# Attention's first sequence in an order of its own, and the next expert layer's first tokens inside attention

### What does this kernel compute?

```python
B, T, E = 8, 512, 256                      # 8 sequences of 512 tokens
x = x + 0.5 * L0_ffn(layernorm(x))         # 16 experts, top 4, and a shared expert
x = x + L0_attn(layernorm(x))              # causal attention
x = x + 0.5 * L0_ffn(layernorm(x))         # the same expert layer, same weights
x = x + 0.5 * L1_ffn(layernorm(x))         # LoRA mixture
x = x + L1_attn(layernorm(x))              # projection, rotation, tanh, group norm
x = x + 0.5 * L1_ffn(layernorm(x))

def L0_attn(x):                            # 16 heads of 16
    q, k, v = rope(x @ Wq.T + bq), rope(x @ Wk.T + bk), x @ Wv.T + bv
    w = softmax(where(causal, -inf, q @ k.T * 16 ** -0.5))
    return (w @ v) @ Wo.T + bo

def L0_ffn(x):
    shared = silu_and_mul(x @ shared_gate_up.T) @ shared_down.T * sigmoid(x @ sgate.T)
    return shared + sum(coef[e] * (silu_and_mul(x @ w13[e].T) @ w2[e].T) for e in top4(x))
```

### What was edited?

The first sequence gets a function `first_batch` on PE, ACT and DVE ahead of the slots. It uses seven banks in place of one, has the rotation's input of the keys in memory of its own, and leaves the third pieces to DVE. The slots now begin at -4. SP writes queries and keys of the first sequence, then reads both. The bias of the residual is added to the first sequence in slot 1. Statistics of the first two sequences and normalisation of the first, for the second expert layer, move into attention's slot 33 (`first_tokens`). Most of the shared expert's up weights are loaded in slot 29, the rest after attention.

```diff
+        def first_tokens(v, L):
+            for b in range(2):
+                if L:
+                    need(v, at["x"], 2 * (b + 1))
+                ffn_stats(v, L, b)
+            if L:
+                need(v, at["xt"], B * KT)
+            ffn_normal(v, L, 0)
...
-            for b in range(2):
-                ffn_stats(v, L, b)
-            ffn_normal(v, L, 0)
+            if L == 0:
+                first_tokens(v, L)
...
-        FIRST = -8
+        FIRST = -4
...
+        FIRST_QK, FIRST_XV = (bank[1], bank[2], bank[3], bank[4]), (bank[0], bank[6])
+
+        def raw_of(n, side):
+            return PT[:, 0, 0:2 * T].rearrange("p (o t) -> p o t", t=T) if n == 0 and side else raw
...
+            def first_batch():                                     # PE
+                need(t, s["xn"], TILES)
+                for k in range(KT):
+                    for j in range(TILES):
+                        m = t.transpose(FIRST_XV[k][:, j * P:(j + 1) * P], xn[:, j, k * P:(k + 1) * P], ident[:, :])
+                    m.then_inc(s["xt"], 1)
+                need(t, s["xnT"], KT)
+                for i in range(4):
+                    for k in range(KT):
+                        m = t.matmul(FIRST_QK[i][:, :], wqkv[:, k, i * P:(i + 1) * P], xnT[:, k, :], start=(k == 0), stop=(k == KT - 1))
+                    m.then_inc(s["qk"], 1)
+                for i in range(2):                                 # values, into FIRST_XV
...
+            first_batch()
+            value_bias()
             for c in range(FIRST, GROUPS + SL):
-                if c == FIRST + 1:
-                    value_bias()
                 slot(c)
...
+            def first_batch():                                     # ACT
+                for k in range(KT):                                # copies of the transposes
...
+                for i in range(4):
+                    need(a, s["qk"], i + 1)
+                    a.activation(raw_of(0, i // 2)[:, i % 2, :], FIRST_QK[i][:, :], ACT.Identity, bias=bqk[:, i:i + 1]).then_inc(s["qkb"], 1)
+                for i in range(2):                                 # copies of the values
...
+                for side in range(2):
+                    for o in range(2):
+                        first_piece(0, side, o)
+                    for o in range(2):
+                        second_piece(0, side, o)
...
+            def last_piece(n, side, o):                            # DVE
+                need(v, s["p1"], 2 * (2 * n + side) + o + 1)
+                v.tensor_tensor(piece[side][:, 2, o, :], turned[side][:, o, :], piece[side][:, 1, o, :], ALU.subtract).then_inc(s["p2"], 2)
+
+            def first_batch():                                     # each of these for o in range(2):
+                # sines(0, 0, o); cosines(0, 0, o); rope(0, 0, o); sines(0, 1, o); cosines(0, 1, o)
+                # rest(0, 0, o); rope(0, 1, o); last_piece(0, 0, o); rest(0, 1, o); last_piece(0, 1, o)
...
-            for n in range(3):
+            spread(0, 0)
+            spread(0, 1)
+            for j in range(TILES):
+                normal(0, j)
+            for n in (1, 2):
                 spread(n, 0)
                 spread(n, 1)
             v.wait_ge(s_w["turns"], 32)
+            first_batch()
...
             for c in range(FIRST, GROUPS + SL):
                 slot(c)
+                if c == GROUPS + 1:
+                    first_tokens(v, 1)
...
+            for side in range(2):                                  # SP
+                write(0, side)
+            for side in range(2):
+                read(0, side)
             for c in range(FIRST, GROUPS):
...
+                if c == GROUPS - SL + 1:
+                    need(sp, s["rope"], 4 * B)
+                    need(sp, s["pv"], TILES * (GROUPS - SL))
+                    load_up(sp, 0, SHARED0, SHARED_END)
+                    load_up(sp, 1, VV_END, SHARED_END)
...
             sp.wait_ge(done["at"], 1)
+            load_up(sp, 1, SHARED0, VV_END)
             load_ffn(sp, 0)                                        # now ws2 alone
```

More of the change, by code:

```diff
@@ L794, in moe_tensor @@
                 ffn_turn(t, L, 1, k)
-            t.wait_ge(s_w["shared"], 48 * (L + 1))
+            t.wait_ge(s_w["shared"], 16 * (4 + 5 * L))
             for si in range(EARLY):
@@ L1124, in project_out @@
                 m.then_inc(s["wo"], 1)
+            def first_batch():
[10 more added lines that the diff above has]
+                for i in range(2):
+                    for j in range(2):
+                        for k in range(KT):
+                            m = t.matmul(FIRST_XV[i][:, j * E:(j + 1) * E], xnT[:, k, (2 * i + j) * P:(2 * i + j + 1) * P],
+                                         wqkv[:, k, 2 * E:3 * E], start=(k == 0), stop=(k == KT - 1))
+                    m.then_inc(s["v"], 1)
             def slot(c):
                 g = c % SL
-                last, near, far = batch_of(c, -1), batch_of(c, 1), batch_of(c, 2)
+                last, near, far = batch_of(c, -1), batch_of(c, 1) if c >= 0 else None, batch_of(c, 2)
                 for r in range(NS):
@@ L1221, in exponentials @@
                              scale=float(D) ** -0.5).then_inc(s["pexp"], 1)
+            def first_batch():
+                for k in range(KT):
+                    need(a, s["xt"], k + 1)
+                    dst = xnT[:, k, :].rearrange("p (h t o) -> p h o t", h=2, o=2)
+                    src = FIRST_XV[k][:, :].rearrange("p (h o t) -> p h o t", h=2, o=2)
+                    for hf in range(2):
+                        ins = a.activation(dst[:, hf], src[:, hf], ACT.Copy)
+                    ins.then_inc(s["xnT"], 1)
+                for i in range(4):
+                    need(a, s["qk"], i + 1)
+                    a.activation(raw_of(0, i // 2)[:, i % 2, :], FIRST_QK[i][:, :], ACT.Identity, bias=bqk[:, i:i + 1]).then_inc(s["qkb"], 1)
+                for i in range(2):
+                    need(a, s["v"], i + 1)
+                    a.activation(VV[0][:, 2 * i:2 * i + 2, :, 0:D], FIRST_XV[i][:, :].rearrange("p (n h d) -> p n h d", h=H, d=D), ACT.Copy)\
+                     .then_inc(s["vb"], 1)
+                for side in range(2):
[3 more added lines that the diff above has]
+                        second_piece(0, side, o)
             def slot(c):
                 g = c % SL
-                last, near, far = batch_of(c, -1), batch_of(c, 1), batch_of(c, 2)
+                last, near, far = batch_of(c, -1), batch_of(c, 1) if c >= 0 else None, batch_of(c, 2)
                 for r in range(NS):
@@ L1283, in sines @@
                 need(v, s["p2"], 4 * (u - 1))
-                v.tensor_tensor(turned[side][:, o:o + 1, :], raw[:, 1 - o:2 - o, :], sine, ALU.mult).then_inc(s["by_sin"], 1)
+                v.tensor_tensor(turned[side][:, o:o + 1, :], raw_of(n, side)[:, 1 - o:2 - o, :], sine, ALU.mult).then_inc(s["by_sin"], 1)
             def cosines(n, side, o):
@@ L1288, in cosines @@
                 need(v, s["by_sin"], 2 * u + 2)
-                v.tensor_tensor(raw[:, o:o + 1, :], raw[:, o:o + 1, :], cosine, ALU.mult).then_inc(s["by_cos"], 1)
+                half = raw_of(n, side)[:, o:o + 1, :]
+                v.tensor_tensor(half, half, cosine, ALU.mult).then_inc(s["by_cos"], 1)
             def rope(n, side, o):
@@ L1294, in rope @@
                 half = turned[side][:, o, :]
-                v.tensor_tensor(half, raw[:, o, :], half, ALU.add if o else ALU.subtract).then_inc(s["rope"], 1)
+                v.tensor_tensor(half, raw_of(n, side)[:, o, :], half, ALU.add if o else ALU.subtract).then_inc(s["rope"], 1)
             def rest(n, side, o):
@@ L1367, in slot @@
                     split_maxima(c + LEAD)
-            for n in range(3):
+            def last_piece(n, side, o):
+                need(v, s["p1"], 2 * (2 * n + side) + o + 1)
+                v.tensor_tensor(piece[side][:, 2, o, :], turned[side][:, o, :], piece[side][:, 1, o, :], ALU.subtract).then_inc(s["p2"], 2)
+            def first_batch():
+                for o in range(2):
+                    sines(0, 0, o)
+                for o in range(2):
+                    cosines(0, 0, o)
+                for o in range(2):
+                    rope(0, 0, o)
+                for o in range(2):
+                    sines(0, 1, o)
+                for o in range(2):
+                    cosines(0, 1, o)
+                for o in range(2):
+                    rest(0, 0, o)
+                for o in range(2):
+                    rope(0, 1, o)
+                for o in range(2):
+                    last_piece(0, 0, o)
+                for o in range(2):
+                    rest(0, 1, o)
+                for o in range(2):
+                    last_piece(0, 1, o)
+            spread(0, 0)
[3 more added lines that the diff above has]
+            for n in (1, 2):
                 spread(n, 0)
@@ L1372, in attn_vector @@
             v.wait_ge(s_w["turns"], 32)
+            first_batch()
```

(29 more changed lines are left out.)

### What does the profiler show before the change?

One profiled execution on the slowest core, in us unless ns is written; L12 is line 12 of the kernel. 1 busy time (PEld: TensorE's weight loads), 2 busy tenths in 40 slices (PEclk: granted clock), 3 DMA queues, 4 the chain that ended last, 5 costly groups with the idle time before them and its releaser, 6 DMA issues. The chain is left out here.

```text
span 2181.8 us, 39606 instructions
## 1 busy us (share of the span) xinstructions
PE 2002.1 (92%) x10172; PEld 1298.6 (60%) x10173; DVE 1190.1 (55%) x3444; ACT 918.1 (42%) x2097; POOL 712.1 (33%) x828
## 2 busy tenths in 40 slices
PE   6899999999897599999999799999999999868896
PEld 4555777777553245555555455567777775456674
DVE  5542333333476477777776355333333336658885
ACT  1111333333374256666665311133333336636553
POOL 4777333333401211111110077753333440011110
PEclk9999999999999689999999799999999999979998
DMA  9623333333263333333330352233333335400000
GB/s 315 204 103 123 111 109 109 109 109 109 91 184 95 116 117 118 118 118 117 116 97 25 139 159 106 108 128 109 109 109 107 111 97 175 138 0 11 20 20 30
DMA packets 122860, 239.32 MB, mean 110 GB/s; under 512 B 21527, under 2 KB 88471, under 8 KB 120343
## 3 DMA queue, kind: packets, MB, share of 16 engines
q1 hardware_dynamic: 94102, 159.70, 24.4%
q0 software_dynamic: 27648, 77.89, 9.5%
q10 hardware_dynamic: 992, 0.27, 0.1%
HBM read 127.95 MB, written 109.45 MB: 109 GB/s over the span
## 5 line engine op out<-in xcount | busy, mean ns | idle before, releaser
L774 POOL DMA_INDIRECT choices_out<-work x288 | 276.1, 959 | 436.0 <-DVE work L729 426.5
L657 PE MATMUL bank<-w,work 128*128 x1152 | 388.5, 460 | 1.1 <-ACT work L693 1.1
L674 PE MATMUL bank<-w,work 88*128 x1152 | 296.0, 379 | 0.0
L1306 DVE TENSOR_REDUCE work<-bank 128x1 f32<-128x384 f32 (+3 forms) x352 | 220.7, 637 | 109.0 <-PE bank L1048 108.3
L1219 ACT ACTIVATE work<-bank 128x512 f32<-128x512 f32 (+1 forms) x352 | 192.7, 555 | 161.2 <-PE bank L1080 158.0
L657 PEld LDWEIGHTS bank<-w,work 128*128 128x128 f32 x1152 | 195.7, 190 | 62.8 <-issue 1.6
L343 PE MATMUL bank<-work,w 128*128 128x512 f32 x440 | 206.2, 620 | 1.5 <-ACT work L408 0.8
L674 PEld LDWEIGHTS bank<-w,work 88*128 88x128 f32 x1152 | 195.6, 190 | 15.8
L693 ACT ACTIVATE work<-bank 128x256 f32<-128x256 f32 x288 | 110.4, 383 | 217.2 <-PE bank L642 198.3
L358 PE MATMUL bank<-ws,work 128*128 128x256 f32 (+1 forms) x768 | 193.8, 398 | 6.4 <-DVE work L606 6.4
L729 DVE COPY work<-bank 128x256 f32<-128x256 f32 x288 | 122.2, 424 | 122.7 <-PE bank L674 122.7
(11 more groups left out here) (238 smaller groups left out, 3320.2 us busy)
## 6 DMA issues: line engine op xcount, KB each, us to landing
work<-slots_in SPq DMA_DIRECT2D x288, 136.0 KB
work<-choices_out SPq DMA_DIRECT2D x64, 512.0 KB, 4.0
pieces<-work SPq DMA_DIRECT2D x96, 256.0 KB, 3.7
w<-pieces SPq DMA_DIRECT2D x64, 384.0 KB
w<-in_w SPq DMA_DIRECT2D x2, 5632.0 KB
w<-in_w SPq DMA_DIRECT2D x2, 2816.0 KB
choices_out<-work POOLq DMA_INDIRECT x288
X<-in_L_attn_x SPq DMA_DIRECT2D x8, 512.0 KB, 9.7
```

The lines of the kernel that those rows point to most:

```text
L657: m = t.matmul(bank[2 + r % 2][:, 0:2 * I], xT[:, r % 2, k * P:(k + 1) * P], w13[:, k, bass.ds(expert[r] * (2 * I), 2 * I)], start=(k == 0 ...
L674: m = t.matmul(bank[6 + h][:, 0:E], hT[:, h, c * P:(c + 1) * P], w2[0:HK, c, bass.ds(expert[r - 2] * E, E)], start=(c == 0), stop=(c == 1))
L774: g.indirect_dma_start(YT[:, :], bass.IndirectOffsetOnAxis(yidx[:, (r - 2) % UNROLL:(r - 2) % UNROLL + 1], 0), ys[:, q, :], None).then_inc ...
L1306: v.tensor_reduce(nmx[:, n, hs[0]:hs[0] + len(hs)], max_bank(m, r)[:, 0:len(hs) * w].rearrange("p (h k) -> p h k", k=w), AX_X, ALU.max, ne ...
```

### What were the times without the change?

| | |
|---|---|
| time, median of 3 runs | 2184.93 us (2184.49 to 2185.77) |
| the profiled execution's own time | 2183.65 us |
| its span | 2181.8 us |
| PE busy | 2002.1 us (92%) |
| DVE busy | 1190.1 us (55%) |
| ACT busy | 918.1 us (42%) |
| POOL busy | 712.1 us (33%) |
| PE busy, 726 to 749 us | 10.29 of 23 us, granted clock 0.57 |
| PE busy, 749 to 772 us | 15.84 of 23 us, granted clock 0.72 |
| PE busy, 1235 to 1240 us | 0 of 5 us |
| DMA, 1240 to 1255 us | 401 to 433 GB/s |

### What was predicted before the run?

Nothing overlaps between phases, so each opening's time until its dense work counts: 2184.9 - 14 (attention's opening) - 5 (next layer's first tokens) = 2165.9 us. Predicted 2166 us, 2160 to 2173 in eight of ten cases.

### What happened to the run time?

The edit saved 0.91% of the run time.

| | before | after |
|---|---|---|
| time, median | 2185.18 us (2184.49 to 2185.77, 4 runs) | 2165.51 us (2164.53 to 2167.84, 4 runs) |
| ratio | | 0.9909 [0.9897, 0.9922] |
| the profiled execution's own time | 2183.65 us | 2167.84 us |
| its span | 2181.8 us | 2166.0 us |
| PE busy | 2002.1 us | 1994.5 us |

The kernel is 19.7 us faster. The two profiled executions differ by less, 15.8 us: the one of before was quicker than all four timed ones of its kernel, the one of after is the slowest of its four.

The account below looks back on a forecast made before the run.

Parts of the forecast that it names:

- the opening: Attention's start, first sequence's serial chain up to the first scores: 14 us earlier, the keys' read landing near 735.
- the boundary: Attention's end to next expert layer: 5 us of first tokens' statistics and normalisation go into DVE's 7.23 us wait.
- the keys' read-back: Attention's opening: the keys' read lands after 9.8 us plus about 1 for sharing with the queries' read, near 735.
- the rest of the opening's chain: First sequence: transposes near 691.5, q and k projected by about 704, v by 708, query pieces at 713.5, key pieces 717.
- Issuing both writes ahead of both reads: Attention's opening: the keys' write no longer stands behind the queries' read and lands near 724.5.
- the weights moved into attention: Weight load inside attention: only keeps the load from becoming the new wait, removes none.
- The way to the other side: Moved load or statistics delay attention's last groups, and half clock gives back everything: 2186 us; chance of slower 0.02.
- The feared half clock: Attention's earlier, denser opening runs at half clock all through, 3.75 us a projection; part of the 2186 us case.

### Why the prediction came out right in its sum, and where its terms missed

**The main cause** is that attention's first sequence is ready sooner: its first scores run 52.6 us behind the previous phase's closing copy in place of 63.0. With this part of the change alone the kernel took 2172.3 us, 14.7 under the 2186.95 of before on the same chip (interval 8.1 to 17.1), and its first scores ran at 52.4. The second cause is the start of the next expert layer, 7.5 us from closing copy to dense matmuls in place of 14.0; with this part alone the kernel took 2180.3 us, 6.6 under (3.5 to 8.1). The two add to 21.3 us, where the whole change measured 19.7 (2185.18 to 2165.51).

**Forecast: 2166 us (2160 to 2173); measured 2165.5.** The forecast gave 14 us to the opening and 5 to the boundary. The traces show 10.4 and 6.5. The sum, 16.9, is 2.8 us short of the timed 19.7. That rest stands in no stage of the two profiled executions, which differ by only 15.8 us, and what it is isn't shown. So the near hit of 0.5 us is partly luck: one term was 3.6 us too large, the other 1.5 too small, and the rest came from outside both.

**The mis-sized term: the keys' read-back.** The forecast took 9.8 us, the time of one read alone, plus about 1 for sharing with the queries' read. In the trace the queries' read is issued from 721.10 on, the keys' from 724.29 on, and the first scores run at 739.84: 18.7 us after the first issue and 15.6 after the keys' own, in place of 10.8. The keys' read was issued 37.0 us behind the closing copy, 1.3 earlier than the 38.3 forecast, so that 3.4 us of the 4.8 remain. Windows show that sharing wasn't nearly free (length, then busy us of PE, PEld, DVE, ACT and POOL, the granted clock, DMA share and GB/s). The kernel after, while the writes run and then the reads alone:

```profile
717.00:721.00 4.00, 2.23 (x8) 1.44 (x8) 0.54 (x2) 0.88 (x3) 0.00 (x0) 0.50 1.02 341
...
729.00:733.00 4.00, 0.91 (x2) 0.00 (x0) 1.29 (x2) 0.69 (x1) 0.00 (x0) 0.83 0.74 205
733.00:737.00 4.00, 0.00 (x0) 0.00 (x0) 0.00 (x0) 0.00 (x0) 0.00 (x0) 0.60 0.76 213
```

The kernel before, with the keys' read alone:

```profile
742.00:748.00 6.00, 0.00 (x0) 0.00 (x0) 0.00 (x0) 0.00 (x0) 0.00 (x0) 0.56 0.73 224
```

The kernel that projects the first sequence's queries and keys through one bank again, with only reads left:

```profile
734.00:738.00 4.00, 0.00 (x0) 0.00 (x0) 1.16 (x2) 0.00 (x0) 0.00 (x0) 0.94 0.74 266
```

While the writes run, all DMA engines are busy and move 341 GB/s. While only the two reads are left the share is 0.74 to 0.76 and they move 205 to 213 GB/s, no more than the 224 GB/s at a share of 0.73 that the one read moved. So a second read adds no rate, and twice the bytes take nearly twice the time; whether the two ran side by side or one behind the other these windows don't tell. Each read has 24 rows (every fourth of 96). The Trainium skill, page "DMA: Bandwidth & Descriptors", section "Why a DMA increments its semaphore by 16 and not by 1", says that a copy runs on the largest number of engines, up to 16, that divides the slowest dimension of both its sides; for 24 rows that is 12 of 16. The traces agree with their shares, 0.73 with one read and 0.74 to 0.76 with two. That is not the whole limit: at the same share of 0.74 the last window above moved 266 GB/s. What sets the rate at that share stays open, and reads cut in another way weren't tried.

**Right: the rest of the opening's chain.** Forecast were transposes 5.4 us and a first write 27.4 us behind the closing copy; measured were 5.3 and 25.7, against 33.0 in the kernel before. Projecting through one bank with one rotation input again costs 4.7 of these 7.3 us, and making the third pieces on GpSimd again costs 1.9, each in one trace; the remaining 0.7 wasn't tried alone. How much of the 4.7 reaches the first scores is open: in that execution they came only 1.5 us later. Issuing both writes ahead of both reads was named as well: with the queries read back before the keys are written, the first scores came 4.8 us later and the kernel took 2171.5 us, 15.5 under before in place of 19.7 (the two intervals, 12.7 to 19.9 and 17.0 to 22.5, overlap).

**Right, a little small: the boundary.** The forecast took only DVE's 5 us between closing copy and PE's first transposes. They went into the 7.2 us in which DVE waited for the last projection, as the forecast said. Another 1.5 us came from TensorE's clock, which the forecast left out. Before, it was granted 0.50 while PE did its first transposes and logits, after 6.0 us with no matmul at all; now PE goes on 0.97 us after its last work and is granted more. One window of each kernel, before and after:

```profile
1240.00:1245.00 5.00, 4.24 (x19) 3.87 (x20) 4.69 (x21) 1.19 (x2) 1.67 (x4) 0.50 1.08 401
```

```profile
1226.00:1230.00 4.00, 3.20 (x22) 2.96 (x22) 3.96 (x16) 1.09 (x2) 1.33 (x2) 0.84 0.76 236
```

The logits before and after:

```profile
1242.70 3.59 PE L312 MATMUL bank<-gates_w,xnT 128*128 128x17 f32 x16 [0.69 <-ACT xnT L408]
```

```profile
1227.88 2.86 PE L312 MATMUL bank<-gates_w,xnT 128*128 128x17 f32 x16 [0.80 <-ACT xnT L408]
```

Eight transposes take 1.10 us in place of 1.94, the logits 2.86 in place of 3.59. In all six profiled kernels that have the tokens early the transposes took 1.09 to 1.10 us and the logits 2.38 to 3.03; in both that have them late, 1.94 and 3.59 to 3.60. The Trainium skill, page "TensorE: Matmul & The Clock Gate", Part 1, puts it so: "the default state is throttled, and activity releases the throttle". The windows agree: 0.50 behind the idle stretch (the lower level, 1.2 GHz), 0.84 without it, a mix of the two levels.

**Right: the weights moved into attention remove no wait, they only prevent a new one.** With all of them loaded behind the closing copy, and the tokens early, PE waited 2.85 us for the last transfer of the shared expert's weights, and the stretch to dense work was 9.3 us in place of 7.5. In this trace the early load is worth 1.8 us. With tokens and load both late PE had no such wait (0.73 us).

**The way to the other side didn't come.** The feared half clock (3.75 us a projection) all through the opening gave nothing back. It stood in the second sequence's first two projections (3.78 and 3.75 us), which lie in the wait for the read-back, and at the start of the first sequence's: the granted clock was 0.53 from 695 to 700 us and 1.00 from 700 to 705, and its four took 9.31 us together. Nor did the moved statistics delay the last groups: DVE still waited 2.40 us for the last projection.

### What carries over to other kernels?

At a phase's start, look for the serial chain of its first item, and give it a schedule of its own: banks and buffers that later items will need are still free then. Put the writes of all parts ahead of the first read-back in a queue that waits in order, and cost two reads of one queue at close to twice the time of one: here 18.7 us where one took 9.8. Before a phase's closing signal, look for idle time of the engine whose work opens the next phase; and once that work is early, check the loads that used to hide behind it.

### What did the runs show of the hardware beyond that?

**The clock after the first scores differs between executions.** Slots -2 to 0 are a mix of short matmuls and waits. The granted clock of the 15 us that begin 25 us after the first scores was 1.00 in the kernel after and in the one with its opening alone; these took 485.9 us from first scores to closing copy. In the four other kernels with the new opening or most of it, it was 0.71 to 0.81, and they took 487.5 to 488.2 us. With the old opening it was 0.89 and 485.7 us in the kernel before, 0.73 and 487.1 us (1239.74 - 752.69) in the one with the boundary alone. The kernel after and the one that projects through one bank again, as windows of that stretch:

```profile
764.84:779.84 15.00, 13.08 (x99) 7.80 (x96) 9.77 (x21) 9.26 (x19) 1.47 (x3) 1.00 0.71 212
```

```profile
766.62:781.62 15.00, 13.81 (x70) 8.28 (x68) 8.67 (x19) 7.57 (x14) 1.84 (x3) 0.72 0.70 212
```

PE is busy for longer and does less: 70 matmuls in place of 99. So up to about 2 us of a difference between two single traces go with the clock, and not with the change; why the clock differs there isn't shown.

**The stretch behind attention varies more.** From the second expert layer's dense work to the end of the span PE, ACT and DVE run the same code in all eight kernels. It took 932.7 us in the kernel after and 933.0 in the one before, but 929.8 with one bank again and 936.7 with the third pieces on GpSimd. That is as much as most of the differences asked about here, and its cause wasn't looked for.

**The same read-back varies.** With both reads issued together, it took 15.5 to 19.6 us from first issue to first scores (15.5 with one bank again; 742.28 - 722.65 = 19.6 with all up weights loaded behind the closing copy), the same bytes by the same rows each time. What sets this wasn't found; it blurs how much of an earlier first write arrives at the scores.
